# A recurrent recommender's opening: turning x, fetching the candidate and the first attention group in another order

**Profile.** The page is one execution under the profiler, slowest core; times in us unless marked ns, Lnnn a source line. Parts: engine busy times, 40 slices in busy tenths (PEclk is TensorE's granted clock), DMA queues, the critical chain, the costliest instruction groups (busy, mean ns, idle before and its releaser), DMA issues.

```text
span 552.9 us, 7415 instructions
## 1 busy us (share of the span) xinstructions
PE 532.9 (96%) x2313; PEld 371.8 (67%) x2313; DVE 494.6 (89%) x827; ACT 317.7 (57%) x504; POOL 252.2 (46%) x269
## 2 busy tenths in 40 slices
PE   3977999999999999999999999999999999999997
PEld 1543676776776776776767767766767767766684
DVE  6568899999999999999999999999999999999666
ACT  1443665665665666665666656656656656665443
POOL 6777745545455364463553554644635545000000
PEclk9999999999999999999999999999999999999999
DMA  5323410322512412322323333322203315002100
GB/s 117 50 50 49 119 31 24 106 24 30 105 20 34 100 28 30 95 30 41 81 36 58 63 34 68 56 29 95 33 24 97 34 21 114 1 0 78 39 1 0
DMA packets 15739, 28.26 MB, mean 51 GB/s; under 512 B 5302, under 2 KB 5687, under 8 KB 15724
## 3 DMA queue, kind: packets, MB, share of 16 engines
q0 software_dynamic: 6656, 13.64, 18.4%
q1 hardware_dynamic: 9068, 14.44, 8.0%
HBM read 27.96 MB, written 0.11 MB: 51 GB/s over the span
## 4 chain that ended last, share of the span: by engine, by line
PE 80%; DVE 8%; POOL 5%; issue 3%; ACT 2%; DMA 1%; DVEq 0%
PE ps_a L794 7%; POOL rows L313 4%; PE ps_a L675 4%; PE ps_au L677 4%; PE ps_au L676 4%; PE ps_au L675 4%; PE ps_a L676 4%; PE ps_a L677 4%; PE ps_z L675 4%; PE ps_z L677 4%; PE ps_z L676 4%; PE ps_x L666 3%; PE ps_att L725 2%; PE ps_r L763 2%; PE ps_a L782 2%
## 5 line engine op out<-in xcount | busy, mean ns | idle before, releaser
L313 POOL DMA_INDIRECT rows<-recent_emb,idx_now x200 | 215.3, 1076 | 54.4 <-issue 47.7
L345 POOL TENSOR_TENSOR pace<-identity 128x1 f32<-128x1 f32 x41 | 23.9, 582 | 154.0 <-DVE h L581 154.0
L404 ACT ACTIVATE n<-n_pre,sm 128x512 f32<-128x512 f32 x50 | 36.2, 724 | 55.1 <-DVE n_pre L546 54.9
L359 ACT ACTIVATE x_hi<-ps_x 128x512 fp32r<-128x512 f32 x50 | 29.7, 593 | 38.5 <-PE ps_x L666 38.5
L794 PE MATMUL ps_a<-rh,w 128*128 128x512 f32 x90 | 45.9, 591 | 0.0
L413 ACT ACTIVATE au<-ps_au,sm 128x512 f32<-128x512 f32 x50 | 34.4, 688 | 18.1 <-PE ps_au L677 17.5
L417 ACT ACTIVATE h_hi<-h 128x512 fp32r<-128x512 f32 x50 | 31.6, 631 | 22.5 <-DVE h L581 21.5
L410 ACT ACTIVATE ar<-ps_a,sm 128x512 f32<-128x512 f32 (+1 forms) x50 | 32.7, 655 | 20.0 <-PE ps_a L782 10.1
L495 DVE TENSOR_TENSOR x_lo<-ps_x,x_hi 128x512 fp32r<-128x512 f32 x50 | 34.2, 685 | 9.1 <-ACT x_hi L359 9.1
L426 ACT ACTIVATE hhat<-ps_a,sm 128x512 f32<-128x512 f32 x45 | 31.0, 689 | 19.1 <-PE ps_a L794 17.8
L570 DVE SCALAR_TENSOR_TENSOR zn<-z,n 128x512 f32<-128x512 f32 x50 | 34.5, 691 | 7.0 <-ACT n L404 7.0
(11 more groups left out here) (224 smaller groups left out, 1410.3 us busy)
## 6 DMA issues: line engine op xcount, KB each, us to landing
score_all<-score_dram SPq DMA_DIRECT2D x50, 256.0 KB, 3.8
rows<-recent_emb,idx_now POOLq DMA_INDIRECT x200, 3.6
w<-weights SPq DMA_DIRECT2D x1, 512.0 KB, 4.8
w<-weights SPq DMA_DIRECT2D x1, 256.0 KB, 4.5
score_dram<-score SPq DMA_DIRECT2D x13, 8.0 KB
w<-weights SPq DMA_DIRECT2D x1, 192.0 KB, 3.2
idx_raw<-recent_idx SPq DMA_DIRECT2D x1, 100.0 KB, 2.0
w<-att_w SPq DMA_DIRECT2D x1, 64.0 KB, 3.8
```

The lines of the kernel that those rows point to most:

```text
L313: nc.gpsimd.indirect_dma_start(rows[:, k % RING, c, :], None, recent_emb, bass.IndirectOffsetOnAxis(ap=idx_now[:, (k // AHEAD) % 2, k % AH ...
L404: nc.scalar.activation(n[:], n_pre[:], ACT.Tanh, bias=col(IH_N)).then_inc(n_ready, 1)
```

**Timings so far.**

| what | before |
|---|---|
| median of 3 runs | 554.07 us (553.89 to 554.22) |
| the profiled execution's own time | 554.74 us |
| its span, first to last instruction | 552.9 us |
| busy: TensorE, VectorE, ScalarE, GpSimd | 532.9 (96%), 494.6 (89%), 317.7 (57%), 252.2 (46%) us |
| busy in 45 to 50 us: TensorE, VectorE | 3.10, 4.31 us of 5.00 |
| busy in 65 to 75 us: TensorE, VectorE | 10.00, 9.59 us of 10.00 |
| granted TensorE clock, whole span | 1.000 |
| rows of x: issue to landing, median | 3.6 us |
| scores copied to all partitions: issue to landing, median | 3.8 us |

**Reference program.**

```python
c_e = cand_emb[candidate_features[:, 0]]
r_e = jax.vmap(lambda tab, ids: tab[ids], in_axes=(0, 1), out_axes=0)(recent_emb, recent_features)
def gru_step(h, x):                    # 50 steps, 512 rows, width 128
    gi = x @ gru_W_ih.T + gru_b_ih
    gh = h @ gru_W_hh.T + gru_b_hh
    r = sigmoid(i_r + h_r); z = sigmoid(i_z + h_z)   # thirds of gi and gh
    n = tanh(i_n + r * h_n)
    h_new = (1 - z) * n + z * h
unit = concatenate([hs, cand_t, hs - cand_t, hs * cand_t], axis=-1)
a = prelu(unit @ att_W1 + att_b1, att_a1)
a = prelu(a @ att_W2 + att_b2, att_a2)
att = sigmoid(a @ att_W3 + att_b3)
def aug_step(h, (x, s)):               # 50 steps over hs, with the scores att
    r = sigmoid(cat(x, h) @ aug_Wr + aug_br); u = s * sigmoid(cat(x, h) @ aug_Wu + aug_bu)
    h_new = (1 - u) * h + u * tanh(cat(r * h, x) @ aug_Wh + aug_bh)
...                                    # then a dense net on user, candidate and the last h
```

**Change tried.** In the opening, x(k+1) is turned in step k between the state's matmuls, where x(k+2) was turned at the end of step k; its split moves to match. GpSimd gathers the candidate's rows after the fifth x (k = 4) instead of after the fourth. The candidate is turned later in step 3, its four products with the states stand together behind the third state, and its term `att_c` moves to step 4. Of the first group's attention the first stage stays in step 4, its VectorE part is divided around `h_lo`, the second stage moves to step 5 ahead of z and the third stage to the middle of step 5. Before the first step some idle matmuls (`spend`) are added, and `nx` goes ahead of z.

```diff
--- before.py
+++ after.py
@@ -225,6 +225,10 @@
 
             return isinstance(i, int) and RING * i + k < LAG
 
+        def first_scores(i, k):
+
+            return isinstance(i, int) and RING * i + k == LAG
+
         def pieces(gru):
 
 
@@ -331,7 +335,6 @@
             pool.wait_ge(idx_copied, 2)
             for k in range(1, AHEAD):
                 gather(0, k)
-            gather_fixed(1, cand_emb)
 
             def step(i, k):
                 t = RING * i + k
@@ -346,6 +349,8 @@
                     elif k == AHEAD:
                         pool.wait_ge(h_ready, 1)
                     gather(i, k + AHEAD)
+                if opening(i, k) and k == 0:
+                    gather_fixed(1, cand_emb)
                 if isinstance(i, int) and t == T - AHEAD:
                     gather_fixed(0, user_emb)
 
@@ -372,6 +377,12 @@
                 count(act, score_stored, 16 * g)
                 nc.scalar.activation(score[:], ps_att[0:G, :], ACT.Sigmoid, bias=col(ATT_B3, G))\
                     .then_inc(score_ready, 1)
+
+            def negative_parts(g):
+
+                act.wait_ge(att2_done, g + 1)
+                nc.scalar.activation(att_p2[:], ps_att[:], ACT.Relu, bias=col(ATT_B2)).then_inc(p2_ready, 1)
+                nc.scalar.activation(att_n2[:], ps_att[:], ACT.Relu, bias=att_nb2[:], scale=-1.0).then_inc(n2_ready, 1)
 
             def step(i, k):
                 t = RING * i + k
@@ -389,21 +400,25 @@
 
                         act.wait_ge(ah_ready, s)
                         nc.scalar.activation(ah_hi[:], ah[:, (k - 1 - LAG) % 2, :], ACT.Copy).then_inc(ah_hi_ready, 1)
-                if opening(i, k) and k == G - 1:
-                    act.wait_ge(fix_turned, 1)
-                    nc.scalar.activation(cand_t[:], ps_att[:], ACT.Copy).then_inc(fix_copied, 1)
-                if scores_later(i, k):
+                if opening(i, k) and k > 0:
+                    split_x(i, k + 1)
+                if first_scores(i, k):
+                    negative_parts(group(i, k - 2))
+                elif scores_later(i, k):
                     make_score(group(i, k - 2))
                 if gru:
                     act.wait_ge(z_done, t + 1)
                     nc.scalar.activation(z[:], ps_z[:], ACT.Sigmoid, bias=bias_z[:]).then_inc(z_ready, 1)
-                if opening(i, k) and k == 0:
-                    split_x(0, 1)
                 if gru:
                     act.wait_ge(n_pre_ready, t + 1)
                     nc.scalar.activation(n[:], n_pre[:], ACT.Tanh, bias=col(IH_N)).then_inc(n_ready, 1)
-                if opening(i, k) and k < LAG - 1:
-                    split_x(i, k + 2)
+                if opening(i, k) and k == 0:
+                    split_x(0, 1)
+                if first_scores(i, k):
+                    make_score(group(i, k - 2))
+                if opening(i, k) and k == G - 1:
+                    act.wait_ge(fix_turned, 1)
+                    nc.scalar.activation(cand_t[:], ps_att[:], ACT.Copy).then_inc(fix_copied, 1)
                 if aug:
                     for p, (cols, reset, _) in enumerate(pieces(gru)):
                         act.wait_ge(ar_done, aug_count(s, p))
@@ -415,11 +430,8 @@
 
                     act.wait_ge(h_ready, t + 1)
                     nc.scalar.activation(h_hi[:, k % RING, :], h[:, k % RING, :], ACT.Copy).then_inc(h_hi_ready, 1)
-                if ends_group(i, k - 1):
-
-                    act.wait_ge(att2_done, group(i, k - 1) + 1)
-                    nc.scalar.activation(att_p2[:], ps_att[:], ACT.Relu, bias=col(ATT_B2)).then_inc(p2_ready, 1)
-                    nc.scalar.activation(att_n2[:], ps_att[:], ACT.Relu, bias=att_nb2[:], scale=-1.0).then_inc(n2_ready, 1)
+                if ends_group(i, k - 1) and not opening(i, k):
+                    negative_parts(group(i, k - 1))
                 if aug:
                     for p, (cols, _, candidate) in enumerate(pieces(gru)):
                         act.wait_ge(ah_done, aug_count(s, p))
@@ -507,6 +519,26 @@
             last.then_inc(att_w_ready, 1)
             split_x(0, 0)
 
+            def first_sum(g):
+
+                dve.wait_ge(att1_done, g + 1)
+                nc.vector.tensor_tensor(att_v1[:], ps_att[:], att_c[:], ALU.add).then_inc(v1_ready, 1)
+
+            def first_output(g):
+
+                dve.wait_ge(v1_ready, g + 1)
+                nc.vector.tensor_scalar(att_n1[:], att_v1[:], 0.0, col(ATT_A1), ALU.min, ALU.mult).then_inc(n1_ready, 1)
+                dve.wait_ge(n1_ready, g + 1)
+                nc.vector.scalar_tensor_tensor(out=att_o1[:], in0=att_v1[:], scalar=0.0, in1=att_n1[:],
+                                               op0=ALU.max, op1=ALU.add).then_inc(o1_ready, 1)
+
+            def second_output(g):
+
+                dve.wait_ge(p2_ready, g + 1)
+                dve.wait_ge(n2_ready, g + 1)
+                nc.vector.scalar_tensor_tensor(out=att_o2[:], in0=att_n2[:], scalar=att_na2[:], in1=att_p2[:],
+                                               op0=ALU.mult, op1=ALU.add).then_inc(o2_ready, 1)
+
             def product(i, k):
 
                 dve.wait_ge(h_ready, RING * i + k + 1)
@@ -544,27 +576,17 @@
                     dve.wait_ge(nx_done, t + 1)
                     dve.wait_ge(rhn_ready, t + 1)
                     nc.vector.tensor_tensor(n_pre[:], ps_nx[:], rhn[:], ALU.add).then_inc(n_pre_ready, 1)
-                if opening(i, k) and k == 0:
-                    split_x(0, 1)
+                if opening(i, k) and k > 0:
+                    split_x(i, k + 1)
+                if first_scores(i, k):
+                    second_output(group(i, k - 2))
                 if gru:
 
                     dve.wait_ge(z_ready, t + 1)
                     nc.vector.tensor_tensor(zh[:], z[:], h[:, (k - 1) % RING, :], ALU.mult).then_inc(zh_ready, 1)
-                    if opening(i, k) and k == G - 1:
-                        dve.wait_ge(fix_copied, 1)
-                        product(i, 0)
-                if ends_group(i, k - 1):
-
-                    g = group(i, k - 1)
-                    dve.wait_ge(att1_done, g + 1)
-                    if isinstance(i, int) and g == 0:
-                        dve.wait_ge(att_c_ready, 1)
-                    nc.vector.tensor_tensor(att_v1[:], ps_att[:], att_c[:], ALU.add).then_inc(v1_ready, 1)
-                    dve.wait_ge(v1_ready, g + 1)
-                    nc.vector.tensor_scalar(att_n1[:], att_v1[:], 0.0, col(ATT_A1), ALU.min, ALU.mult).then_inc(n1_ready, 1)
-                    dve.wait_ge(n1_ready, g + 1)
-                    nc.vector.scalar_tensor_tensor(out=att_o1[:], in0=att_v1[:], scalar=0.0, in1=att_n1[:],
-                                                   op0=ALU.max, op1=ALU.add).then_inc(o1_ready, 1)
+                if ends_group(i, k - 1) and not opening(i, k):
+                    first_sum(group(i, k - 1))
+                    first_output(group(i, k - 1))
                 if gru:
                     dve.wait_ge(n_ready, t + 1)
                     nc.vector.scalar_tensor_tensor(out=zn[:], in0=z[:], scalar=1.0, in1=n[:],
@@ -583,25 +605,26 @@
                     if k % G == 0:
                         dve.wait_ge(att1_done, group(i, k))
                     product(i, k)
-                if opening(i, k) and k < LAG - 1:
-                    split_x(i, k + 2)
+                if opening(i, k) and k == 0:
+                    split_x(0, 1)
+                if opening(i, k) and k == G - 1:
+                    dve.wait_ge(fix_copied, 1)
+                    for state in range(G):
+                        product(i, state)
+                if opening(i, k) and k == G:
+                    dve.wait_ge(cand_done, 1)
+                    nc.vector.tensor_scalar(att_c[:], ps_au[:], col(ATT_B1), None, ALU.add).then_inc(att_c_ready, 1)
+                    dve.wait_ge(att_c_ready, 1)
+                    first_sum(0)
                 if gru:
                     dve.wait_ge(h_ready, t + 1)
                     dve.wait_ge(h_hi_ready, t + 1)
                     nc.vector.tensor_tensor(h_lo[:, slot, :], h[:, slot, :], h_hi[:, slot, :].bitcast(fp32),
                                             ALU.subtract).then_inc(h_lo_ready, 1)
-                if opening(i, k) and k == G - 1:
-                    product(i, 1)
-
-                    dve.wait_ge(cand_done, 1)
-                    nc.vector.tensor_scalar(att_c[:], ps_au[:], col(ATT_B1), None, ALU.add).then_inc(att_c_ready, 1)
-                    product(i, 2)
-                if ends_group(i, k - 1):
-
-                    dve.wait_ge(p2_ready, g + 1)
-                    dve.wait_ge(n2_ready, g + 1)
-                    nc.vector.scalar_tensor_tensor(out=att_o2[:], in0=att_n2[:], scalar=att_na2[:], in1=att_p2[:],
-                                                   op0=ALU.mult, op1=ALU.add).then_inc(o2_ready, 1)
+                if opening(i, k) and k == G:
+                    first_output(0)
```

(51 more changed lines are left out.)

**Forecast.** GpSimd's gathers were taken to bound the opening, the sixth x staying at 44.4 us. The first steady step gains 5.3 us, the score 1.5; 1.8 to 2.2 us carry through, giving 551.9 us, range 550.4 to 553.4.

**Effect.** Run time stayed within half a per cent, down by 0.30%.

The changed kernel takes 552.58 us (median of 14 runs, 552.13 to 553.20) against 553.87 us for the kernel before (14 runs, 553.28 to 554.96): 1.3 us less by the medians. The ratio is 0.9970 (1.7 us), 95% interval 0.9959 to 0.9981, so 1.0 to 2.3 us less. The profiled execution of the kernel before was one of its longer ones (554.74 us, 0.87 us over that median); the one of the changed kernel took 552.54 us, close to its median. The two traces together therefore show somewhat more than the medians do: 2.2 us.

A forecast was written before the change was run, and what follows sets the result against it.

The forecast's parts named there:

- what bounds the opening: Opening: GpSimd's gathers, issued one after another, set the pace, so TensorE still turns the sixth x at 44.4 us.
- its count from 44.4: Step 4: sixth x turned at 45.05, split 45.7, z until 46.6, tanh until 47.4, state begun near 48.15, ended at 48.85.
- the spread attention: First steady step: later attention stages add a matmul pair of about 1 us and VectorE waits, leaving the score 1.5 us earlier.
- the score's copies: First weighing: row copies of the score need about 4 us, so their reader, possible at 61.3, waits until about 63.2.

**Why the prediction was right in its outcome, and where a step of it failed.**

**Outcome.** Forecast were 551.9 us, range 550.4 to 553.4, and a faster kernel; measured 552.58 us. The gain was put at 2.2 us and is 1.3 us by the medians and 1.7 us by the ratio, with an interval of 1.0 to 2.3 us. (Steps are counted from 0; step t makes state t, the fifth x is that of step 4, the sixth that of step 5. Of a step's matmuls, r and nh need the last state alone; rhn is VectorE's first product with them.)

**Main cause.** The kernel got faster because TensorE no longer takes the turn of a late x ahead of the state's own matmuls. Before, the fifth x's rows landed near 38.0 us, the state of step 2 was ready at 35.54, and TensorE, which had the turn first in its order, stood 2.53 us; r and nh of step 3 need nothing of that x and ran only at 38.47. With the new order they start at 36.23, and step 3's state starts at 41.59 instead of 43.97. From step 2's state to step 3's it took 9.12 us before and 6.33 with the new order (attention put back), and to step 4's another 10.18 and 9.78: 2.8 of the 3.2 us gained between them fall in step 3. With only x's order left of the change, and with it the splits, the candidate's turn, products and term in their new places, the idle matmuls and `nx` ahead of z in the first step, the kernel took 552.04 us, 0.9956 of the kernel before (0.9943 to 0.9970): the whole gain. The Trainium skill's page "PSUM — Partial Sum Buffer", section "Engine vs sequencer instructions", says that matmuls start and complete in program order; the rows agree, as the matmuls behind the turn waited with it.

**The fifth x alone brings about half.** Moving the fifth x alone, in the kernel before, brought 0.9979 (0.9970 to 0.9989), about 1.2 us: from step 2's state to step 3's it took 7.50 us, and then VectorE stood 1.83 us for the sixth x with a remainder, three products and the candidate's term queued behind it, so that step 4 took 10.97 us. Moving the sixth x alone brought 1.0002 (0.9991 to 1.0013). The kernel that moves both gains about 2.4 us by the ratio of 0.9956, more than the two together, but it also has the candidate's products and term in their new places and the idle matmuls: the kernel before with both late x moved and nothing else was not tried, so how much of the other 1.2 us comes from moving the sixth x with the fifth is not shown. The first step's part brought nothing forward: step 2's state came at 34.85 before and between 35.27 and 35.64 in the kernels with the new start.

**The step that failed: what bounds the opening.** The forecast took GpSimd's gathers as what bounds the opening, so that the sixth x, at 44.4 us, would stay the time from which all else is counted, and it looked for the gain only behind it. That x was turned at 45.11 us without a wait: its last rows were issued at 40.04, and no gather in that stretch took longer than 3.7 us to land, so they were there by 43.8. After the change steps 1 to 3 are a chain of matmuls and vector work, 6.3 us a step (r matmuls at 29.91, 36.23 and 42.54), and the late rows are there when it comes. The wait that held step 3, 2.53 us for the fifth x, stood in the trace of before and was not used. That the forecast still came near is luck at this step: its count from 44.4 and the true chain happened to meet, and step 4's state, forecast for 48.15, started at 48.77.

**What was right: much of the lead is given back by the first weighing.** Forecast was that the spread attention would bring the first steady step 5.3 us forward and the score only 1.5, so that the first weighing (the augmented recurrence's first product with a score) would wait for the score's copies until 63.2 and carry 1.8 to 2.2 us through. Measured: the step's last r matmul at 51.50 instead of 56.35 (4.85 us), the score at 57.65 instead of 58.63 (1.0 us), the weighing at 63.06 behind a wait of 1.04 us (the forecast had about 1.9), 1.96 us earlier than before, and that lead still there at the end. With the first weighing given the candidate's values in place of the score, the wait is gone and the kernel took 551.76 us, 0.9951 of the kernel before. The score's wait is only the smaller part of what was given back: the lead of 5.4 us at step 4's state was already 3.1 us at step 5's (59.87 against 62.96), because the attention's later stages had moved into step 5: from step 4's state to step 5's it took 11.1 us in the changed kernel, and 8.8 both before and with the attention put back.

**The parts of the change that bring nothing.** With the first group's attention put back (two stages in step 4, the third early in step 5), the state of step 4 started 3.0 us later, yet the kernel took 552.00 us, 0.9957 (0.9944 to 0.9971). One trace of each puts the cost of the spread at 0.63 us (503.35 against 502.72 us from step 2's state to the last update); the times of the two kernels, measured in different sets of runs, have intervals that overlap, and do not settle so small a difference. The candidate's rows put back ahead of the fifth x change nothing: 552.04 against 552.00 us, and the fifth x was still turned without a wait.

**Why the gain looks smaller in the medians than in the two traces.** The traced execution of the kernel before took 554.74 us, where the median is 553.87. Its opening depends on when rows land: a second trace of it, 0.33 us shorter, had the turn of the sixth x 0.25 us and the first weighing 0.26 us earlier. The rest of the scatter was not traced in that kernel.

**What to carry to other kernels.**

On an engine that works in order, put what waits for a transfer behind everything that is ready without it, on every engine that handles the data: here one late turn ahead of ready matmuls held TensorE 2.5 us, and moving that one alone left a stand of 1.83 us on VectorE for the next. Before counting from a transfer's landing, look which instruction stood idle for it, for how long, and whether the chain would have been there earlier. Work brought forward is worth only what its slowest reader uses: the state 5.4 us earlier at one point became 3.1 us one step on, because work had only moved into that step, and 2.0 us at the first weighing, because a small result still had to go through DRAM and back.

**What the runs showed of the hardware that was not expected.**

A stand of TensorE of about 2.5 us can cost it its clock, but does not always. After the stand of 2.53 us for the fifth x the first trace of the kernel before had a granted clock of 1.00 from 38 to 42 us, and the kernel with the sixth x alone moved 0.61 and 0.53, with matmul pairs of 1.91 and 1.77 us instead of 1.02 and an execution of 556.14 us. The second trace of the kernel before kept 1.00 there (stand of 2.56 us) and lost it at the start instead, 0.50 from 14 to 16 us behind a stand of 2.52 us for the first x; step 2's state came no later for it. The Trainium skill's page "TensorE: Matmul & The Clock Gate", section "What's actually happening", lists two states of the clock, 1.2 GHz idle or cold and 2.4 GHz busy or warm; the rows at 0.50 and 1.00 agree with the two levels.

Over 28 runs of the kernel before in the experiments the mean granted clock of an execution was between 0.993 and 1.000; the three at 0.993 took 555.63 to 555.88 us, those at 0.999 and 1.000 took 553.75 to 554.88. All runs with the new order, 29 in four kernels, had 0.999 or 1.000. Which part of the change keeps the clock is not shown: the new order has no stand for the fifth x, but its idle matmuls also fill the start (no wait for the first x in the changed kernel, and 1.00 from 12 to 18 us), and with the fifth x alone moved, where that long stand is gone but the start is the old one, the mean was 0.994 to 1.000. The mean has a limit, too: in the first trace of the kernel before a pair at 13.13 us took 1.91 us with 1.00 on record. The larger part of the gain does not need the clock: the first traces, both at 1.000, differ by 2.2 us, and of the nine runs of the kernel before that stand beside the kernel with attention and candidate's rows put back, the four at 0.999 took 553.75 to 554.64 us against 551.84 to 552.12.
